# Closing merge of a two-layer graph network: bias added to the second table's rows, own rows scaled by GpSimd, factors and partial results in PSUM, two of seven chunks clipped by ScalarE

**Profiler page.** How to read it: one execution, slowest core, us unless ns; L and a number is a source line. 1 busy time by engine, 2 the same in 40 slices (tenths; PEclk the granted TensorE clock), 3 DMA queues, 4 the chain that set the end, 5 groups by cost and what they waited for, 6 DMA issues and landing times. The chain is left out here.

```text
span 4392.4 us, 102713 instructions
## 1 busy us (share of the span) xinstructions
PE 3336.7 (76%) x22344; PEld 2893.4 (66%) x22345; DVE 3174.0 (72%) x9806; ACT 2616.1 (60%) x7731; POOL 3093.8 (70%) x3273
## 2 busy tenths in 40 slices
PE   6899999999999999999746665666666666666663
PEld 4788888888888888888635555555555555555552
DVE  4888888888888888888855655655655555565557
ACT  3666666666666666666247666666666666666661
POOL 1777777777777777777417777777777777777772
PEclk8999999999999999999767777777777777777776
DMA  3544444444444444444422222222222222222224
GB/s 93 120 114 113 114 113 113 114 114 113 115 112 115 113 112 115 114 112 115 95 72 60 60 60 59 60 59 60 60 60 60 60 60 59 60 59 60 59 59 107
DMA packets 460839, 383.35 MB, mean 87 GB/s; under 512 B 306532, under 2 KB 405447, under 8 KB 460587
## 3 DMA queue, kind: packets, MB, share of 16 engines
q0 software_dynamic: 104464, 225.97, 22.6%
q1 hardware_dynamic: 349098, 148.72, 13.4%
q10 hardware_dynamic: 7024, 6.42, 0.5%
HBM read 366.67 MB, written 14.15 MB: 87 GB/s over the span
## 5 line engine op out<-in xcount | busy, mean ns | idle before, releaser
L683 POOL DMA_INDIRECT gat_rows<-table,src_k x1614 | 1531.7, 949 | 497.2 <-issue 465.1
L683 POOL DMA_INDIRECT gatv_rows<-table,src_k x1614 | 1525.9, 945 | 492.6 <-issue 463.9
L848 PE MATMUL gatv_msg<-we,gatv_attrT 128*128 128x132 f32 x3516 | 715.0, 285 | 19.5 <-issue 5.0
L890 PE MATMUL gatv_agg<-gatv_val,gatv_hot 128*128 128x201 f32 x3516 | 704.1, 336 | 26.2 <-DVE acc L1108 21.8
L890 PE MATMUL gat_agg<-gat_val,gat_hot 128*128 128x144 f32 x3516 | 698.9, 349 | 2.3 <-DVE acc L1108 2.3
L850 PE MATMUL gatv_msg<-xr,gatv_hotT 128*128 x3516 | 687.5, 278 | 0.0
L890 PEld LDWEIGHTS gat_agg<-gat_val,gat_hot 128*128 128x128 f32 x3516 | 632.0, 249 | 6.1 <-issue 3.1
L757 ACT ACTIVATE gat_hot<-iota,gat_place 128x128 f32<-128x128 f32 x1758 | 573.7, 390 | 69.7 <-PE gat_agg L890 58.4
L775 ACT ACTIVATE gat_hotT<-gat_hotT_ps 128x384 bf16<-128x384 f32 x586 | 281.2, 480 | 558.0 <-PE gat_hotT_ps L825 557.5
L890 PEld LDWEIGHTS gatv_agg<-gatv_val,gatv_hot 128*128 128x128 f32 x3516 | 580.2, 191 | 37.4 <-issue 35.9
L848 PEld LDWEIGHTS gatv_msg<-we,gatv_attrT 128*128 128x128 f32 x3516 | 534.4, 191 | 82.4 <-issue 78.5
(11 more groups left out here) (270 smaller groups left out, 5679.3 us busy)
## 6 DMA issues: line engine op xcount, KB each, us to landing
gatv_attrT<-in_attrT SPq DMA_DIRECT2D x586, 96.0 KB
gatv_val<-in_attr SPq DMA_DIRECT2D x586, 96.0 KB
gatv_rows<-table,src_k POOLq DMA_INDIRECT x1614
gat_rows<-table,src_k POOLq DMA_INDIRECT x1614
gat_res<-resets_r SPq DMA_DIRECT2D x118, 60.5 KB
gatv_res<-resets_r SPq DMA_DIRECT2D x118, 30.2 KB
own<-table SPq DMA_DIRECT2D x1, 3332.0 KB, 17.2
m_own<-table SPq DMA_DIRECT2D x7, 462.0 KB, 7.1
```

Source lines behind the costliest of these rows:

```text
L683: pool.indirect_dma_start(rows[:, at:at + RW], None, lay.table, bass.IndirectOffsetOnAxis(t.src_k[:, group * GS + j:group * GS + j + 1], 0 ...
L848: pe.matmul(out, attrT[q][:, j * P:(j + 1) * P], t.we[:, :, :].rearrange("k h r -> k (h r)"), start=True, stop=False)
L890: ins = pe.matmul(agg[q % 2][:, 0:VW], hot[c.slot][:, s, :], val[c.slot][:, s, :], start=j == 0, stop=j == GS - 1)
```

**Starting point.**

| what | value |
|---|---|
| median of three runs | 4393.68 us |
| the profiled execution | 4394.22 us |
| its span, from first to last instruction | 4392.40 us |
| busy: DVE | 3174.0 us, 72% of the span |
| busy: POOL | 3093.8 us, 70% |
| busy: ACT | 2616.1 us, 60% |
| second layer's `edges` | 2288.4 to 4340.2 us |
| `finish` | 4340.5 us to the end |

**Reference program.**

```
h = max(layernorm(x), 0)
xw = (h @ W).reshape(N, 8, 16)
a_s, a_d = sum(xw * att_src), sum(xw * att_dst)          # per node and head
e = leaky(a_s[src] + a_d[dst])                            # edges and one loop per node, slope 0.2
p = exp(e - max over edges of the same dst)
alpha = p / (sum over the same dst of p + 1e-16)
out = x + relu(sum over the same dst of xw[src] * alpha + bias)
```

**Modification.** In `middle`, POOL adds the second layer's bias to the 16 features of every head of each staged trio (17 additions of 128x3x8x16), and a piece of the table is stored when its trios have got their bias. In `edges` of the second layer SP loads `own1` ahead of the first resets instead of behind the last, and DVE makes the own scores after its fourth batch. In `finish`:

- the two operations on own scores are gone, two steps of the denominator are one, and the two factors are multiplied apart: the loop's into SBUF, the sums' into PSUM;
- DVE writes the scaled sums of a chunk to one of two PSUM tiles (`part`), and adds the own rows there;
- POOL scales the own rows;
- the bias addition is gone;
- for chunks 1 and 3 (HELPED) ACT clips into `res` and POOL adds the input; for the other five DVE does both in one operation;
- three buffers `res` stand in place of two.

```diff
 @@ edges, SP and DVE
+            if not edge:
+                sp.dma_start(t.own1[:, :, :], lay.table.rearrange("(w p) d -> p w d", p=P)).then_inc(t.own_in, 16)
             run(sp, load)
             if not edge:
-                sp.dma_start(t.own1[:, :, :], lay.table.rearrange("(w p) d -> p w d", p=P)).then_inc(t.last_in, 16)
                 sp.dma_start(t.x1[:, :].rearrange("p (w d) -> p w d", d=D), lay.x_in.rearrange("(w p) d -> p w d", p=P)).then_inc(t.last_in, 16)
-                sp.dma_start(t.bias1[:, :], bc(io.bias1, P, D)).then_inc(t.last_in, 16)
...
+            def own_scores():
+                dve.wait_ge(t.own_in, 16)
+                a_dst = lay.dst_table[:, :].rearrange("p (w h) -> p w h", h=H)
+                dve.tensor_tensor(t.own_sc[:, :, :], t.own1[:, :, :].rearrange("p w (h r) -> p w h r", r=R)[:, :, :, C], a_dst, ALU.add).then_inc(looped, 1)
+                dve.wait_ge(looped, 1)
+                dve.scalar_tensor_tensor(t.own_sc[:, :, :], t.own_sc[:, :, :], SLOPE, t.own_sc[:, :, :], ALU.mult, ALU.max).then_inc(looped, 1)
...
                 batch(Batch(no, no % RING, no // RING))
+                if no == RING and not edge:
+                    own_scores()
 @@ middle, SP and POOL
             for a, b in STORES:
-                sp.wait_ge(staged, -(-b // 3) if b < WINDOWS else TRIOS)
+                sp.wait_ge(biased, -(-b // 3) if b < WINDOWS else TRIOS)
...
+            for i in range(TRIOS):
+                pool.wait_ge(staged, i + 1)
+                rows1 = stage[:, trio(i), :].rearrange("p w (h r) -> p w h r", r=R1)[:, :, :, 0:C1]
...
+                pool.tensor_tensor(rows1, rows1, wide, ALU.add).then_inc(biased, 1)
 @@ finish, ACT, POOL and DVE
+            for r in HELPED:
+                act.wait_ge(joined, r + 1)
+                if r >= 3:
+                    act.wait_ge(stored[r % 3], 16 * (r // 3))
+                act.activation(flat(r), part[r % 2], ACT.Relu).then_inc(clipped, 1)
...
+            def loop_rows(r):
+                b = own[:, chunk(r), :, 0:C]
+                pool.tensor_tensor(b, b, bc(loop_fac[:, chunk(r), :].unsqueeze(3), P, CH, H, C), ALU.mult).then_inc(looped, 1)
+            def add_clipped(i, r):
+                pool.wait_ge(clipped, i + 1)
+                pool.tensor_tensor(flat(r), flat(r), input_of(r), ALU.add).then_inc(made[r % 3], 1)
+            for r in range(CHUNKS):
+                loop_rows(r)
+                if r - 2 in HELPED:
+                    add_clipped(HELPED.index(r - 2), r - 2)
...
-                step(dve.tensor_tensor(den[:, :, :], den[:, :, :], fac[:, 1], ALU.add))
-                step(dve.tensor_scalar(den[:, :, :], den[:, :, :], 1e-16, None, ALU.add))
+                step(dve.scalar_tensor_tensor(den[:, :, :], den[:, :, :], 1e-16, fac[:, 1], ALU.add, ALU.add))
                 step(dve.reciprocal(den[:, :, :], den[:, :, :]))
-                step(dve.tensor_tensor(fac[:, :, :, :], fac[:, :, :, :], bc(den[:, :, :].unsqueeze(1), P, 2, WINDOWS, H), ALU.mult))
+                step(dve.tensor_tensor(loop_fac[:, :, :], fac[:, 1], den[:, :, :], ALU.mult), False)
+                step(dve.tensor_tensor(sum_fac, fac[:, 0], den[:, :, :], ALU.mult))
...
             def scale(r):
-                a, b = sums[:, chunk(r), :, 0:C], own[:, chunk(r), :, 0:C]
-                dve.tensor_tensor(a, a, wide(0, r), ALU.mult).then_inc(scaled, 1)
-                dve.tensor_tensor(b, b, wide(1, r), ALU.mult).then_inc(looped, 1)
+                if r - 2 in HELPED:
+                    dve.wait_ge(clipped, HELPED.index(r - 2) + 1)
+                elif r >= 2:
+                    dve.wait_ge(made[(r - 2) % 3], (r - 2) // 3 + 1)
+                dve.tensor_tensor(heads(part[r % 2]), sums[:, chunk(r), :, 0:C], bc(sum_fac[:, chunk(r), :].unsqueeze(3), P, CH, H, C),
+                                  ALU.mult).then_inc(scaled, 1)
...
-                dve.tensor_tensor(out[:, :, :].rearrange("p w (h c) -> p w h c", c=C), sums[:, chunk(r), :, 0:C],
-                                  own[:, chunk(r), :, 0:C], ALU.add).then_inc(joined, 1)
+                dve.tensor_tensor(heads(part[r % 2]), heads(part[r % 2]), own[:, chunk(r), :, 0:C], ALU.add).then_inc(joined, 1)
...
-                dve.scalar_tensor_tensor(flat, flat, 0.0, t.x1[:, r * CH * D:(r + 1) * CH * D], ALU.max, ALU.add).then_inc(made, 1)
+                if r >= 3:
+                    dve.wait_ge(stored[r % 3], 16 * (r // 3))
+                dve.scalar_tensor_tensor(flat(r), part[r % 2], 0.0, input_of(r), ALU.max, ALU.add).then_inc(made[r % 3], 1)
```

More of the change, by code:

```diff
@@ L66 @@
 WEIGHTS = 4
+HELPED = [1, 3]
 KEPT = {8: (0, 32)}
@@ L1201, in middle @@
         raw, att2 = sb("raw", [P, D]), sb("att2", [P, 2, D])
+        out_bias = sb("out_bias", [P, D])
         banks = [kit.ps(f"m_bank{i}", [P, 512], F32, ctx) for i in range(8)]
@@ L1296, in _ @@
                     means_of(r + 2)
+            pool.wait_ge(bias_in, 16)
+            for i in range(TRIOS):
+                pool.wait_ge(staged, i + 1)
+                rows1 = stage[:, trio(i), :].rearrange("p w (h r) -> p w h r", r=R1)[:, :, :, 0:C1]
+                wide = bc(out_bias[:, :].rearrange("p (h c) -> p h c", h=H1).unsqueeze(1), P, trio(i).stop - trio(i).start, H1, C1)
+                pool.tensor_tensor(rows1, rows1, wide, ALU.add).then_inc(biased, 1)
         @block.tensor
@@ L1622, in sem @@
             return kit.sem("f_" + name)
-        raw, sl, seen, old, new, den = (sb(k, [P, WINDOWS, H]) for k in ("raw", "sl", "seen", "old", "new", "den"))
+        seen, old, new, den, loop_fac = (sb(k, [P, WINDOWS, H]) for k in ("seen", "old", "new", "den", "loop_fac"))
         down, fac = sb("down", [P, 2, WINDOWS, H]), sb("fac", [P, 2, WINDOWS, H])
-        res = [sb(f"res{i}", [P, CH, D]) for i in range(2)]
+        res = [sb(f"res{i}", [P, CH, D]) for i in range(3)]
+        sum_fac = kit.ps("f_sum_fac", [P, 512], F32, ctx)[:, 0:WINDOWS * H].rearrange("p (w h) -> p w h", h=H)
+        part = [kit.ps(f"f_part{i}", [P, 1024], F32, ctx)[:, 0:CH * D] for i in range(2)]
         acc = t.acc[:, :].rearrange("p (w v) -> p w v", v=VW)
@@ L1629, in finish @@
         own = t.own1[:, :, :].rearrange("p w (h r) -> p w h r", r=R)
-        a_dst = lay.dst_table[:, :].rearrange("p (w h) -> p w h", h=H)
         vec, grown = sem("vec"), sem("grown")
-        scaled, looped, joined, biased = sem("scaled"), sem("looped"), sem("joined"), sem("biased")
-        made, stored = sem("made"), [sem("stored_even"), sem("stored_odd")]
-        SCORE, DOWN, ALPHA = 2, 7, 12
+        scaled, looped, joined, clipped = sem("scaled"), sem("looped"), sem("joined"), sem("clipped")
+        made, stored = [sem(f"made{i}") for i in range(3)], [sem(f"stored{i}") for i in range(3)]
+        DOWN, DENS, ALPHA = 5, 7, 9
         block = ctx.enter_context(nc.Block())
@@ L1638, in chunk, with flat, input_of @@
             return slice(r * CH, (r + 1) * CH)
+        def flat(r):
+            return res[r % 3][:, :, :].rearrange("p w d -> p (w d)")
+        def input_of(r):
+            return t.x1[:, r * CH * D:(r + 1) * CH * D]
         @block.sync
@@ L1642, in _ @@
             for r in range(CHUNKS):
-                sp.wait_ge(made, r + 1)
+                sp.wait_ge(made[r % 3], r // 3 + 1)
                 at, full = r * CH * P, CH if r < CHUNKS - 1 else CH - 1
[L1645 to L1648, removed]
+                sp.dma_start(io.out[at:at + full * P, :].rearrange("(w p) d -> p w d", p=P), res[r % 3][:, 0:full, :]).then_inc(stored[r % 3], 16)
+            sp.dma_start(io.out[NODES - LASTW:NODES, :], res[(CHUNKS - 1) % 3][0:LASTW, CH - 1, :]).then_inc(stored[(CHUNKS - 1) % 3], 16)
+            for e in range(3):
+                sp.wait_ge(stored[e], 16 * ((CHUNKS + 2 - e) // 3 + (1 if (CHUNKS - 1) % 3 == e else 0)))
         @block.scalar
@@ L1653, in _ @@
             act.activation(fac[:, :, :, :], down[:, :, :, :], ACT.Exp).then_inc(grown, 1)
+            for r in HELPED:
[3 more added lines that the diff above has]
+                act.activation(flat(r), part[r % 2], ACT.Relu).then_inc(clipped, 1)
+        @block.gpsimd
+        def _(pool):
+            def loop_rows(r):
[4 more added lines that the diff above has]
+                pool.tensor_tensor(flat(r), flat(r), input_of(r), ALU.add).then_inc(made[r % 3], 1)
+            pool.wait_ge(vec, ALPHA)
+            pool.wait_ge(t.last_in, 16)
+            for r in range(CHUNKS):
+                loop_rows(r)
+                if r - 2 in HELPED:
+                    add_clipped(HELPED.index(r - 2), r - 2)
         @block.vector
@@ L1665, in factors @@
             def factors():
[L1666 to L1669, removed]
+                sl = t.own_sc
                 step(dve.tensor_scalar(seen[:, :, :], sums[:, :, :, C], 0.5, BIG, ALU.is_gt, ALU.mult))
@@ L1710, in _ @@
             factors()
+            dve.wait_ge(t.last_in, 16)
             scale(0)
@@ L1715, in _ @@
                     scale(r + 1)
```

(4 more changed lines are left out.)

21 lines of the change are left out of this document (9 added, 12 removed).

**Effect.** Change in run time: -0.39%.

The changed kernel takes 4376.14 us (median of six runs, 4373.09 to 4377.44) against 4393.08 us of the kernel before beside it (six runs, 4391.66 to 4394.38): a ratio of 0.9961, 95% interval 0.9949 to 0.9972. The profiled execution took 4375.91 us with a span of 4374.1 us, 18.3 us less than the span before. The forecast was 4378.2 us in a range of 4372.5 to 4386.5.

The account below looks back on a forecast made before the run. POOL's gathers were taken to bound the second layer's `edges`, transfers the end of `middle`, DVE `finish`. 4394.22 - 16.7 (`finish`) + 1.2 (middle) + 0 (own rows) = 4378.7, less 0.54 to the median: 4378.2 us, range 4372.5 to 4386.5.

Parts of the forecast that it names:

- The bound: Whole kernel: POOL's gathers pace the second layer's `edges`, transfers the end of `middle`, DVE's chain of waits `finish`.
- Factors: Start of `finish`: own-score operations go (1.42 us), one denominator step saves 0.38; POOL and the sums' factor start at 4349.7.
- Merge, DVE: Merge in `finish`: 35 DVE operations become 19 at 1.04 us each, 19.8 us, with no surcharge for PSUM.
- Merge, POOL: Merge in `finish`: nine two-input POOL operations on 896 numbers, 2.07 us each; 1.88 or 2.4 as bounds.
- Middle: End of `middle`: DVE's statistics operations wait for POOL's bias additions, two waits of 0.6 to 0.7 us; 1.2 us lost.
- Own rows first: Second layer's `edges`: loading own rows first moves a 2.4 us gather loss to the start; the end's stays; net 0.
- Exclusion in the merge: Rival, merge in `finish`: DVE operations with one PSUM operand also wait for POOL, 38.4 us, time 4395.3; chance 0.04.
- Short rows: Rival, POOL's scalings and bias additions: runs of 16 numbers cost extra, 6.4 us a scaling, 20 to 27 slower; chance 0.04.
- queue behind the whole load: Rival, start of second layer's `edges`: first gathers wait for the own rows' load, 17.2 us lost, time 4393.0; chance 0.05.
- Sum: Whole kernel: 4394.22 - 16.7 + 1.2 + 0 = 4378.7 us for an execution like the profiled one; median 4378.2.

**Why the prediction was right, and where it was off.**

*The bound.* Right. The end of the kernel is one chain on DVE, and 16 operations taken out of it shorten it by their time. In `edges` POOL's gathers set the end, in the middle the transfers.

*Factors.* Right: first factor operation to first scaled sums took 4349.35 - 4340.17 = 9.18 us after, where 4349.7 - 4340.50 = 9.2 was predicted.

*Merge, DVE.* Right: the seven joinings, seven scalings and five clips take 1.08 to 1.10 us each, so an operand in PSUM costs no more. The Trainium skill (VectorE: DVE Perf Modes, The TRN2 errata — SBUF-src ops pay a fixed extra latency per instruction) gives a PSUM source 120 cycles where an SBUF source has 58, at 0.96 GHz an estimate of 0.065 us more for each operation. The traces do not show it: the same joining took 1.08 us with all in SBUF, in the stretch where POOL was through, and 1.09 us here.

*Merge, POOL.* Too dear, and this is the term that missed in size. The scalings were put at 2.07 us from the row nearest in size, L1287 with 924 numbers. They take 1.70 to 1.72, but for the first, which took 1.96 as it started under a DVE operation with both inputs in SBUF. The additions of the input do take 2.07 to 2.08. Only the first joining waits for POOL, which is ready 2 us ahead of the last one. But POOL's price is not the whole miss of 1.25 us between 17.95 and 16.7: for a cheaper POOL, at 1.88, the prediction itself had 17.2. Counted from the first factor operation, the first joining began at 10.81 us where 11.3 was predicted, and that is mostly POOL's start: it was put behind the end of the sums' factor, at 9.2, and came at 8.74, under that operation. From the joining on, 18 operations were priced at 19.2 us, with a few tenths for joinings that wait for POOL and for a store; they needed 18.45, 1.025 each, without one such wait.

*Middle.* Right in cause and size: two waits of 0.6 us each, 1.2 us. Holding the additions back, and leaving them out, both take the two waits away. What the prediction did not see is TensorE's clock. TensorE now idles 2.86 us before the last trios, where it idled 1.60; from 2274 to 2276 us its granted clock is 0.50, the lower of its two levels, where it was 1.00 before; and DVE waits longer for its rows (timeline of DVE, first before, then after):

```profile
2273.27 0.18 DVE L1581 TENSOR_TENSOR a_dst<-m_bank,m_std 128x24 f32<-128x24 f32 x1 [1.23 <-PE m_bank L1352]
```

```profile
2274.78 0.18 DVE L1601 TENSOR_TENSOR a_dst<-m_bank,m_std 128x24 f32<-128x24 f32 x1 [1.85 <-PE m_bank L1372]
```

So the last staging ends 29.2 us after the first, where it was 27.0: 2.2 us later, of which the transfers hide 1.0. They can hide more than that. Six traces have the additions made as the trios come, and TensorE idles 2.9 us there in all six; in three the clock fell so, in three (operands in SBUF, no chunk clipped by ACT, loads in pieces) it stayed at 1.00. The last staging ends 27.8 to 30.1 us after the first, and yet the first gather comes 37.75 to 38.07 us after the first staging in all of them.

*Own rows first.* Net 0 was forecast and can't be told from what came. The stall at the start is there, smaller than taken: 1.5 us (1.51 - 0.30 and 0.62 - 0.30) for 2.4; the one at the end is 3.76 - 0.30 = 3.5 us for 3.4. First to last gather took 2027.56 us, before 2027.66. The stretch to the first factor operation is 1.3 us shorter, and the prediction had allowed up to 1 us for a quieter last batch; but this stretch scatters by 2.8 us over traces with the same loads in the same places, and its part behind the last gather is shortest in the kernel with both loads at the end, so this gain is not shown. What is shown is that the loads cost something wherever they stand whole: the three traces with pieces have 2047.03 to 2047.82, the eight others 2049.41 to 2052.20.

*The rivals.* Exclusion in the merge did not come, and moving the operands to SBUF makes it come, at 13.7 us: the mechanism was real, and the PSUM operand in each DVE operation is what keeps it off. Short rows are out: a scaling with runs of 16 numbers took 1.71 us, where 4.4 was needed to lose. Gathers did not queue behind the whole load: the longest gap at the start is 1.51 us, where the rival had 17.2 lost.

*Sum.* 4394.22 - 17.95 + 1.2 - 1.3 - 0.3 = 4375.9, the profiled execution, against 4378.7 in the prediction. Of these 2.8 us 1.25 are the merge, and 1.6 lie in the two stretches that scatter as much.

**What to carry to other kernels.**

Where work of one engine's queue goes to a second engine, look whether the two take turns at SBUF: here the merge went from 36.35 us to 20.1 with one DVE input in PSUM, and only to 33.7 with both in SBUF. A row in which both engines already work side by side tells it beforehand. A large load beside indirect gathers cost 1.5 us of gaps at the start of this loop and 3.5 at its end; in pieces that follow the loop's own progress it cost none at the start and 2.6 or less at the end. Before giving the helping engine one more chunk, look at which store goes out last: a chunk that was ready late but had to be stored before another moved transfers into the tail, and lengthened it by 1.7 us.

**What the runs showed that was not expected.**

An operation of POOL on 896 numbers, with one operand that is a factor repeated over 16 neighbours, took 1.71 us; one with two full operands took 2.07 to 2.08. The two differ in the operation too (a product and a sum), and no run separates them.

Where two engines take turns, an operation's length is no longer its own cost: it holds the wait for the other. In the kernel with all operands in SBUF an addition of POOL took 3.00 us and a scaling mostly 2.56, and an operation of DVE 2.5 to 3.0, where 2.07, 1.71 and 1.08 are their lengths when they don't meet. The merge grew by 13.7 us, and POOL's nine operations last 16.1 us when nothing stops them (7 x 1.71 + 2 x 2.07): most of that came on top of DVE's.
